# Eight sums on GpSimd instead of six, in a two-layer graph network of 64 graphs

### What does this kernel compute?

```
A      = adj + I;  d = (row sums of A + 1e-6) ** -0.5
x1     = layernorm(x + relu((d A d) x W0^T + b0))
u, v   = x1 W1[:128] + b1, x1 W1[128:]
h[i,j] = relu(u[i] + v[j])                      # 128 x 128 pairs of nodes, 128 features
y[i,j] = layernorm(h[i,j] W2 + b2) * gamma + beta
out    = layernorm(x1 + sum over j of adj[i,j] y[i,j])
```

### What does the change do?

`SUMMED` gets pairs 14 and 2, so that eight pairs a batch are made in the way described above, each with one h unit less on VectorE. The sums get a fourth buffer. The sum for pair 15 now starts after VectorE's pair 14 instead of 13, and GpSimd does the sum for pair 2 of the next batch ahead of `combine`.

```diff
--- before.py
+++ after.py
@@ -24,10 +24,11 @@
     HRING = 8
     EARLY = 4
 
-    SUMMED = (8, 9, 11, 13, 15, 3)
-
-    GATE = (5, 6, 9, 11, 13, 1)
-    SUMBUF = 3
+    SUMMED = (8, 9, 11, 13, 14, 15, 2, 3)
+    HERE = 6
+
+    GATE = (5, 6, 9, 11, 13, 14, 0, 1)
+    SUMBUF = 4
     RING = 3
 
     TURN = [p % RING for p in range(PAIRS - 1)] + [1]
@@ -320,7 +321,7 @@
             def add_uv(s, n, first):
                 p = SUMMED[n]
                 before = SUMMED[n - SUMBUF]
-                b = s + 1 if n == len(SUMMED) - 1 else s
+                b = s if n < HERE else s + 1
                 late = int(p >= EARLY)
                 gp.wait_ge(u_late if late else u_early, b)
                 gp.wait_ge(uv_late if late else uv_early, b)
@@ -328,7 +329,7 @@
                 if n >= SUMBUF:
                     gp.wait_ge(h_act, (s - 1) * PAIRS + (before + 1))
                 elif not first:
-                    gp.wait_ge(h_act, ((s - 1) if n == SUMBUF - 1 else (s - 2)) * PAIRS + (before + 1))
+                    gp.wait_ge(h_act, (s - 2 if n + SUMBUF < HERE else s - 1) * PAIRS + (before + 1))
 
                 gp.wait_ge(h_dve, (b - 1) * PAIRS + (GATE[n] + 1))
                 u = uv[:, late, 0, :].rearrange("p (g b c r) -> p g b c r", g=2, b=2, r=2)[:, :, 1, p, :]
@@ -387,12 +388,15 @@
                 add_uv(s, 4, first)
                 if not last:
                     keep_x1(s + 1, ahead)
+                add_uv(s, 5, first)
                 newton(s, 0)
                 weights(s, 0, here)
+                if not last:
+                    add_uv(s, 6, first)
                 if not first:
                     combine(s - 1)
                 if not last:
-                    add_uv(s, 5, first)
+                    add_uv(s, 7, first)
                 if not first:
                     finish(s - 1, back)
 
@@ -631,7 +635,8 @@
 
             def summed_units(s, p):
                 n = SUMMED.index(p)
-                ac.wait_ge(uplusv_ready, ((s - 1) * len(SUMMED) if p == SUMMED[-1] else (s - 1) * len(SUMMED) + (n + 1)))
+
+                ac.wait_ge(uplusv_ready, (s - 1) * len(SUMMED) if p == SUMMED[-1] else (s - 1) * len(SUMMED) + (n + 1))
                 ac.activation(h[:, p % HRING, :, :].rearrange("p (g e) n -> p g e n", g=2)[:, :, VUNITS:UNITS, :], uplusv[:, n % SUMBUF, :, :, :],
                               ACT.Relu).then_inc(h_act, 1)
 
@@ -739,6 +744,8 @@
             move_u(1, u_late)
             move_v(1, uv_late)
             for p in range(1, LEAD):
+                if p in SUMMED:
+                    unit_of_vector(p)
                 half_units(p)
             iteration(1, True, False)
             with ac.Fori(2, BATCH) as s:
```

### What did one profiled run look like?

How to read it: one execution, slowest core, us unless ns; L and a number is a source line. 1 busy time by engine, 2 the same in 40 slices (tenths; PEclk the granted TensorE clock), 3 DMA queues, 4 the chain that set the end, 5 groups by cost and what they waited for, 6 DMA issues and landing times.

```text
span 2394.7 us, 179023 instructions
## 1 busy us (share of the span) xinstructions
PE 2365.6 (99%) x76342; PEld 2241.1 (94%) x76342; DVE 2311.7 (97%) x8728; ACT 2284.4 (95%) x4996; POOL 1137.5 (48%) x2303
## 2 busy tenths in 40 slices
PE   7999999999999999999999999999999999999998
PEld 6999999999999999999999999999999999999998
DVE  7999999999999999999999999999999999999998
ACT  7999999999999999999999999999999999999996
POOL 3444544444445444444444444444544445444443
PEclk9999999999999999999999999999999999999999
DMA  1000000000000000000000000000000000000000
GB/s 26 9 13 8 13 13 9 13 10 12 13 8 13 13 9 13 10 12 13 8 13 13 8 13 9 12 13 8 13 13 8 13 9 13 13 8 13 11 7 7
DMA packets 39058, 27.31 MB, mean 11 GB/s; under 512 B 4528, under 2 KB 38448, under 8 KB 38448
## 3 DMA queue, kind: packets, MB, share of 16 engines
q1 hardware_dynamic: 37584, 17.06, 2.6%
q10 hardware_dynamic: 864, 0.33, 0.1%
HBM read 13.18 MB, written 4.19 MB: 7 GB/s over the span
## 4 chain that ended last, share of the span: by engine, by line
PE 94%; ACT 3%; issue 2%; DVE 0%; ACTq 0%; DMA 0%; POOL 0%; POOLq 0%; DVEq 0%
PE ring L770 71%; PE contr L784 20%; PE misc L755 3%; ACT a L651 2%; ACT h L643 1%; PE ring L761 0%; DMA b1c<-in_b 0%; ACT h L635 0%; ACTq L727 0%; ACT h L630 0%; ACTq L226 0%; DVE st L433 0%; ACTq L649 0%; ACT uv L656 0%; DVE h L425 0%
## 5 line engine op out<-in xcount | busy, mean ns | idle before, releaser
L770 PE MATMUL ring<-w2m,h 128*32 128x128 f32 x65536 | 1994.6, 273 | 12.4 <-ACT a L651 7.1
L770 PEld LDWEIGHTS ring<-w2m,h 128*32 128x32 f32 x65536 | 1905.1, 110 | 107.9 <-issue 35.0
L433 DVE BATCH_NORM_STATS2 st<-a 128x6 f32<-128x256 f32 x4096 | 1446.2, 409 | 61.4 <-ACT a L651 57.0
L651 ACT ACTIVATE a<-ring 128x1024 f32<-128x1024 f32 x1024 | 1245.1, 1216 | 81.5 <-PE ring L770 79.4
L425 DVE TENSOR_SCALAR h<-uv 128x128 f32<-128x128 f32 x3712 | 872.6, 288 | 1.0 <-ACT uv L659 1.0
L643 ACT ACTIVATE h<-uv 128x128 f32<-128x128 f32 x2564 | 823.5, 416 | 0.1
L784 PE MATMUL contr<-a,z 128*32 128x258 f32 x8192 | 664.7, 395 | 0.0
L335 POOL TENSOR_TENSOR uplusv<-uv 128x512 f32<-128x512 f32 x383 | 400.2, 1045 | 402.8 <-DVE h L425 387.8
L784 PEld LDWEIGHTS contr<-a,z 128*32 128x32 f32 x8192 | 327.1, 110 | 25.5 <-issue 0.3
L635 ACT ACTIVATE h<-uplusv 128x512 f32<-128x512 f32 x383 | 250.3, 654 | 0.0
L304 POOL TENSOR_TENSOR nw<-y,var 128x64 f32<-128x64 f32 x127 | 41.2, 324 | 431.9 <-ACT y L677 431.9
(11 more groups left out here) (79 smaller groups left out, 993.4 us busy)
## 6 DMA issues: line engine op xcount, KB each, us to landing
adjn<-in_adj SPq DMA_DIRECT2D x64, 64.0 KB, 2.0
nodes<-in_x SPq DMA_DIRECT2D x64, 64.0 KB, 2.1
adjt<-in_adj_t SPq DMA_DIRECT2D x64, 64.0 KB, 1.9
out<-adjn SPq DMA_DIRECT2D x64, 64.0 KB, 1.6
ident<-in_ident ACTq DMA_DIRECT2D x1, 64.0 KB, 2.3
w0t<-in_w_t ACTq DMA_DIRECT2D x1, 64.0 KB, 2.3
b0r<-in_b ACTq DMA_DIRECT2D x1, 64.0 KB, 3.0
w2raw<-in_w SPq DMA_DIRECT2D x1, 64.0 KB, 2.8
```

Of the source, the lines that this page charges most:

```text
L433: last = ve.bn_stats(st[:, n0:n0 + 2, :].rearrange("p e c -> p (e c)"), a[:, 2 * g + b, 0:2 * HID])
L651: ac.activation(a[:, 4 * p:4 * p + 4, :].rearrange("p c (w e) -> p c e w", e=2)[:, :, :, 0:HID], ring[:, r:r + 2, :].rearrange("p r x -> p ...
L770: last = pe.matmul(ring[c:c + 32, 2 * TURN[p] + half, HID * e:HID * (e + 1)], h[:, p % HRING, half * UNITS + e, c:c + 32], w2m[:, :], star ...
```

### How long did it take before?

| | |
|---|---|
| time, median of 3 (lowest to highest) | 2404.66 us (2402.63 to 2405.81) |
| profiled execution: its time, its span | 2396.51 us, 2394.7 us |
| busy share of PE / PEld / DVE / ACT / POOL | 99 / 94 / 97 / 95 / 48% |
| chain that ended last | PE 94%, ACT 3%, issue 2% |
| granted clock of TensorE | 0.999 |
| first and last start of a batch's last GpSimd operation (L362), 63 of them | 92.3 us, 2380.1 us |
| GpSimd's sums (L335) | 383 of 1045 ns |
| VectorE's h units (L425) | 3712 of 288 ns |

### Did it help?

Run time stayed within half a per cent, down by 0.31%.

| | before | after |
|---|---|---|
| time, median of 8 (lowest to highest) | 2402.05 us (2400.53 to 2405.81) | 2394.99 us (2392.68 to 2397.92) |
| profiled execution: its time, its span | 2396.51 us, 2394.7 us | 2395.26 us, 2393.4 us |

The changed kernel takes 0.9969 of the time (95% interval 0.9959 to 0.9980), 7.1 us less. The two profiled executions differ by only 1.3 us, because that of before was quicker than any of its eight timed ones. So part of the gain can't be read from these two traces alone, and a further trace of the kernel before is among the experiments.

What follows compares the result with a forecast made beforehand. TensorE was taken to bound the kernel, at 36.6 us of work in each 36.9 us batch. Removing the 0.13 us wait ahead of pair 1 in 63 batches saves 8 us, giving 2397 us, range 2387 to 2406 us.

Steps and rivals of the forecast that it cites:

- TensorE sets the pace: Steady batches: TensorE works 36.6 us of each 36.9 us, so other engines can give back at most 19 us.
- Pair 14's relief is worth nothing: Around pair 14 ScalarE already waits for TensorE, so the 0.2 us won there becomes idle time.
- The wait ahead of pair 1: TensorE waits for ScalarE's pair 15 copy to free a slot; relieving pair 2 removes this, 0.13 us x 63 = 8 us.
- The way to the other side: GpSimd's combining beside VectorE's units of pair 1 makes pair 1 late by 0.1 us a batch, ending at about 2411 us.
- The other wait, before pair 15: TensorE's wait before pair 15 has the full activations of pair 0 ahead of it, so it stays.

### Why was the prediction right, and which step of it was not?

The forecast was 2397 us (2387 to 2406), faster. The kernel took 2394.99 us, 0.9969 (0.9959 to 0.9980) of the time before, and 0.9990 (0.9981 to 0.9999) in a second comparison. The second, 0.1%, would have fallen in the class "within 0.2%", which had a chance of 0.30.

Several kernels stand beside these two, each timed eleven times and traced once: with GpSimd's eight sums made but the two new ones not used, with pair 14 or pair 2 alone relieved, with ScalarE alone relieved, and the kernels before and after once more. That makes eight traces.

**The main cause** is the relief in making pair 2, and ScalarE's share of it is enough. With pair 2 alone relieved the kernel took 2395.91 us against 2398.90 us, ratio 0.9987 (0.9978 to 0.9996). With pair 14 alone relieved the ratio was 1.0000. With GpSimd's sums made and not used it was 0.9996 (0.9987 to 1.0005). With VectorE's share of both pairs put back, so that ScalarE alone was relieved, it was 0.9983 (0.9974 to 0.9992). The runs don't split this last one by pair, and ScalarE is relieved in it by 0.6 us a pair where the change gives 0.2 us. So they don't show that VectorE's relief adds nothing.

**TensorE sets the pace: held.** A batch takes 36.86 to 36.98 us in all eight traces, over 36.6 us of matmuls, so there was little to win.

**Pair 14's relief is worth nothing: held for this pair alone.** ScalarE's wait ahead of its copy of pair 12 grew from 0.48 to 0.64 us, and the time did not move (1.0000, 0.9991 to 1.0009, so 2 us to either side are not excluded).

**The wait ahead of pair 1 costs 0.13 us a batch, 8 us in all: failed.** This is the step on which the sum stood. The wait was real and it went, as forecast: ScalarE's copy of pair 15 came to end 0.37 us ahead of TensorE's loads for pair 1 instead of 0.14 us (mean of 62 batches). But it was idle time of the weight loads, not of the matmuls. The loads ran 0.23 us ahead of the matmuls where nothing held them and 0.12 us ahead with the wait, and the matmuls started when they would have. From the start of pair 0 to that of pair 2 it took 4.422 and 4.424 us in the two traces with the wait (batches 3 to 63) and 4.420 and 4.421 us without it, with pair 2 alone relieved and in the changed kernel: 0.001 to 0.004 us a batch, at most about 0.2 us in all where 8 us were forecast. The chain of waits of the kernel before had it already, since it goes from pair 0 over the contraction to pair 1 (the second and third row) without a gap:

```profile
1235.47 1.75 PE ring L770 x64
1237.22 0.46 PE contr L784 x8
1237.68 1.75 PE ring L770 x64
```

**Where the gain was instead.** The traces show three places.

The first is the granted clock, once in an execution. Ahead of pair 15 of batch 1 TensorE's matmuls waited 2.03 to 2.31 us for a copy of ScalarE in the two traces of the kernel before and in that with the sums unused. In all three the granted clock was 0.50 (1.2 GHz) for 3.41 us soon after. With pair 2, pair 14 or both relieved, or ScalarE alone, the wait was 1.37 to 1.88 us, and in all five traces the clock stayed at 1.00. From pair 15 of batch 1 to pair 2 of batch 2 that is 8.51 against 6.88 to 6.89 us, 1.6 us of an execution. Each build was traced in one execution, so how often its clock falls there is not known. With pair 14 alone relieved it did not show in the median; in that trace the stretch of pair 14 was 0.02 us a batch longer than in the kernel before, 1.3 us in all, which would offset it, though one trace can't show that it does. How the relief of pair 2 shortens this first wait was not followed.

The second is inside pairs 2 and 4. Between the second trace of the kernel before and that with pair 2 alone relieved, both from one comparison and 3.5 us apart, batches 3 to 63 are shorter by 36.958 - 36.916 = 0.042 us each, 2.6 us in all. Pairs 2 and 4 give 0.037 + 0.017 us of it and pair 14 0.012 us, and others take some back. (With the 1.6 us that is more than 3.5 us; the start and the rest of batch 1 took 0.6 us more.) Pairs 2 and 4 are where TensorE most often stops inside a pair, over 0.3 us, as if for the next 16.4 KB of its own program. Of batches 2 to 63 there were 11 such stops in that trace of the kernel before, 12 with the sums unused and 9 with pair 14 alone, but 3 with pair 2 alone, 6 and 1 in two of the changed kernel, and none with ScalarE alone relieved.

The third is the wait ahead of pair 15, below.

**Why ScalarE's lead should spare TensorE these stops is argued, not shown.** TensorE's queue stood still ahead of pair 1 while it waited for the copy. A queue that reaches its places later may also ask later for its next part of the program: the transfers began 2.48 us ahead of the place where they were wanted in pair 2, and 2.82 us with the pair relieved. But the first trace of the unchanged kernel has 2.81 us and only 4 stops, so the number of stops also varies from one execution to the next.

**The way to the other side did not come.** GpSimd's combining of the last result beside VectorE's units of pair 1 was to make TensorE late by 0.1 us a batch. It does run beside them, but with the sums in their new place and nothing relieved the ratio was 0.9996.

**The other wait, before pair 15, stays: held, but not to the last.** The weight loads wait 0.37 us there before and 0.35 us after, mean of 62 batches. This wait does delay matmuls. In the chain of the kernel before, TensorE stands 0.05 us and the matmuls behind it take 1.95 us in place of 1.75 us:

```profile
1232.55 0.05 issue
1232.59 1.95 PE ring L770 x64
```

That is 0.25 of the 0.3 us by which a batch exceeds its matmuls. With both pairs relieved the stretch of pair 14, which ends with this wait, is 0.024 to 0.030 us a batch shorter than in the two traces of the kernel before, 1.5 to 1.9 us in all. The forecast put this at nothing.

**The size came out close by luck.** 8 us was forecast. The first comparison gave 7.1 us and the second 2.1 us, while the term forecast is worth at most about 0.2 us. Why pairs 2 and 4 became shorter stays open.

### What carries over to other kernels?

Idle time ahead of TensorE's weight loads is a loss only as far as the matmuls behind it start later: compare the starts of the matmuls, or from the start of one group of loads to the one after next, before a wait is multiplied by the number of batches. On a kernel within a per cent or two of its matmul time, most of what another engine is relieved of becomes idle time: here ScalarE's work fell by 32 us and its waits for TensorE grew by 26 us. Read the granted clock by stretch, at the start above all: a mean of 0.999 hid a fall to 0.50 that cost 1.6 us, on the scale of the whole gain. When the forecast difference is 0.3%, take more than one trace of the kernel before: a single execution can be 6 us off its median.

### What did the runs show of the hardware that was not expected?

- TensorE stops inside a run of matmuls with no wait on a semaphore, for 0.3 to 0.85 us. The stops recur at the same instructions in different kernels, in all of which TensorE's program is the same. A transfer of 16.4 KB of instructions took 1.05 to 1.14 us in the mean, and the stops of all traces ended 2.20 to 2.96 us after the start of such a transfer and 1.2 to 1.6 us after its end. That they are waits for the next part of the program is inferred from this.
- TensorE's granted clock fell to 0.50 for 3.41 us, 0.9 to 1.2 us after its matmuls had resumed from 2.03 to 2.31 us of idle time, in three traces. It did not in the five where the idle time was 1.37 to 1.88 us. Sixteen contractions took 2.02 us at the lower clock and 1.13 us at the higher.
- Eleven runs of one kernel can spread by 3.3 us (pair 2 alone) or by 4.6 us (the kernel before), and the 33 runs of before beside them by 9.5 us. With the sums unused eleven runs spread by 9.8 us, and with ScalarE alone relieved by 2.4 us: the kernel with the most lead was also the steadiest.
- The median of the unchanged kernel was 2402.05, 2398.90 and 2395.77 us in three comparisons, 6.3 us from highest to lowest, about as much as the change is worth; only ratios from within one comparison can be used.
